# Audio tower on eight cores: keys and values of all pairs in three passes, ten u turned by DMA, matmuls of ones behind the first convolution, all orders remade

### What is the reference?

```python
# tokens: x is (128, 250, 256); conv over pairs of time steps, T = 125, C = 256
fused = einsum("btkc,ock->bto", x.reshape(B, T, 2, C), conv_w) + conv_b
h = layernorm(gelu(layernorm(fused) * g1 + b1 + mean(x over k))) * g2 + b2
# attention, causal, on a = layernorm(h)
scores = a @ qk @ a.T / 16;  h = h + softmax(scores) @ a @ ov
# feed-forward of 1024, weights rounded to -1, 0, 1, activations to 8 bits
q = act_quant(layernorm(h));  u = silu(q @ w_gate.T) * (q @ w_up.T)
h = h + act_quant(u) @ w_down.T
```

### Which lines change?

`hT_hi` and `hT_lo` steps are now there for all eight pairs (before for pairs 0, 1, 2, 6 and 7), so that pairs 3, 4 and 5 get split operands and three products too. TensorE turns u for 10 to 15 (before also for 1, 3, 4 and 6), and the DMA queue for 0 to 9. Behind the convolution of pair 0 come five matmuls of ones. All five lists are in a new order, and steps have changed engine: of VectorE's, one of two `hT_lo`, two of four `norm_a`, two of eight `add_ffn`, `attn_hi:1` and `attn_lo:1`, `copy_v:6` and `q_round:1` have gone, while one `sum_x`, two `norm_3`, `q_int:2`, `copy_qT:7` and `copy_pT:6` have come. ScalarE gets four `u_int`, three `hT_hi` and two `ffn_scale` more and four `copy_uT` fewer. GpSimd gets four `hT_lo` more. The number of buffers is as before.

```diff
 WARMUPS = 12
+KEEP_WARM = 5
@@ def conv(p) on TensorE
                 last.then_inc(signal("conv", p), 1)
+                if not p:
+                    for _ in range(KEEP_WARM):
+                        pe.matmul(gate_ps[:, 0:P], ones[:, :], ones[:, :], start=True, stop=True)
@@ TENSOR_ORDER, its beginning and its end
-    conv:0/2 turn_x:0/1 conv:1/3 turn_x:1/0 conv:2/2 turn_x:2/1 conv:3/3 turn_x:3/0 conv:4/2 weight_total:0/1
-    conv:5/3 turn_h:1/0 turn_x:4/1 conv:6/2 turn_h:0/1 make_aT:1/0 turn_x:5/3 make_v:1/1 make_aT:0/0 make_v:0/1
+    conv:0/2 turn_x:0/3 conv:1/1 turn_x:1/3 conv:2/0 turn_x:2/1 conv:3/2 conv:4/3 turn_x:3/0 conv:5/1 turn_x:4/0
+    weight_total:0/3 turn_h:1/2 turn_h:0/3 conv:6/0 turn_x:5/3 make_aT:1/2 make_aT:0/3 make_v:1/1 turn_h:2/3
...
-    turn_u:10/1 make_up:14 make_gate:15 down:9/0 turn_u:11/1 make_up:15 down:10/2 turn_u:13/1 down:11/0
-    turn_u:12/3 turn_u:14/1 down:13/0 down:12/3 turn_u:15/2 down:14/1 down:15/0
+    make_up:12 make_gate:13 turn_q:7/1 down:7/2 make_up:13 make_gate:14 turn_u:10/0 down:9/3 make_up:14
+    make_gate:15 turn_u:12/1 down:8/2 make_up:15 turn_u:11/0 down:10/1 turn_u:13/3 down:11/2 turn_u:14/1
+    down:13/0 down:12/3 turn_u:15/0 down:14/2 down:15/0
@@ SYNC_ORDER
-    turn_q:2 turn_u:0 turn_q:3 turn_u:2 turn_q:4 turn_q:5 turn_u:5 turn_u:7 turn_u:8 turn_u:9 store:1 store:2
-    store:4 store:0 store:5 store:3 store:6 store:7 store:8
+    turn_q:2 turn_u:0 turn_q:3 turn_q:4 turn_u:1 turn_u:2 turn_q:5 turn_u:3 turn_u:4 turn_u:5 turn_u:6 turn_u:7
+    turn_u:9 turn_u:8 store:3 store:1 store:4 store:0 store:2 store:5 store:6 store:7 store:8
```

More of the change, by code:

```diff
@@ L44 @@
 WARMUPS = 12
+KEEP_WARM = 5
 TENSOR_ORDER = """
-    conv:0/2 turn_x:0/1 conv:1/3 turn_x:1/0 conv:2/2 turn_x:2/1 conv:3/3 turn_x:3/0 conv:4/2 weight_total:0/1
-    conv:5/3 turn_h:1/0 turn_x:4/1 conv:6/2 turn_h:0/1 make_aT:1/0 turn_x:5/3 make_v:1/1 make_aT:0/0 make_v:0/1
-    turn_h:2/0 make_scores:1/2 make_scores:0/0 conv:7/1 turn_p:1/3 make_aT:2/2 turn_x:6/3 turn_p:0/0
-    make_scores:2/2 make_pv:1/0 make_pv:0/3 turn_h:3/2 turn_x:7/1 make_v:2/0 turn_p:2/3 make_aT:3/2 make_v:3/1
-    turn_h:5/0 make_scores:3/2 make_pv:2/3 make_aT:5/0 turn_p:3/1 make_v:5/2 turn_q:0/3 make_scores:5/1
@@ L53 @@
[L53 to L57, removed]
@@ L58 @@
-    turn_u:4/2 make_up:9 make_gate:10 down:3/1 turn_u:6/2 make_up:10 make_gate:11 down:4/1 turn_q:6/2 make_up:11
-    down:5/3 make_gate:12 down:6/2 make_up:12 make_gate:13 turn_q:7/2 down:7/3 make_up:13 make_gate:14 down:8/0
-    turn_u:10/1 make_up:14 make_gate:15 down:9/0 turn_u:11/1 make_up:15 down:10/2 turn_u:13/1 down:11/0
-    turn_u:12/3 turn_u:14/1 down:13/0 down:12/3 turn_u:15/2 down:14/1 down:15/0
+    conv:0/2 turn_x:0/3 conv:1/1 turn_x:1/3 conv:2/0 turn_x:2/1 conv:3/2 conv:4/3 turn_x:3/0 conv:5/1 turn_x:4/0
@@ new lines @@
+    weight_total:0/3 turn_h:1/2 turn_h:0/3 conv:6/0 turn_x:5/3 make_aT:1/2 make_aT:0/3 make_v:1/1 turn_h:2/3
+    make_scores:0/2 conv:7/3 make_aT:2/1 make_v:0/2 make_scores:1/0 turn_p:0/1 make_scores:2/2 turn_x:6/1
+    turn_p:1/3 make_pv:0/0 turn_h:3/3 turn_p:2/1 make_pv:1/2 turn_x:7/3 make_v:2/1 make_aT:3/0 turn_h:5/3
+    make_v:3/2 make_scores:3/0 make_pv:2/3 make_v:5/2 make_aT:5/1 turn_h:4/0 turn_p:3/3 turn_q:0/2
+    make_scores:5/1 make_pv:3/3 make_gate:0 make_aT:4/2 make_up:0 make_v:4/3 make_gate:1 turn_q:1/1 turn_h:6/2
@@ new lines @@
+    make_up:1 make_gate:2 make_scores:4/3 turn_h:7/1 make_up:2 turn_p:5/0 make_gate:3 make_pv:5/1 make_up:3
+    make_gate:4 make_aT:7/2 turn_p:4/3 make_up:4 make_aT:6/0 make_pv:4/2 make_gate:5 make_scores:6/0
+    make_scores:7/2 make_up:5 make_v:6/1 turn_p:6/3 make_gate:6 turn_p:7/0 make_up:6 make_pv:6/3 make_v:7/2
+    make_gate:7 down:0/1 make_up:7 make_gate:8 make_pv:7/3 make_up:8 make_gate:9 down:1/2 make_up:9 make_gate:10
+    down:2/3 down:3/0 make_up:10 turn_q:6/2 make_gate:11 down:4/0 make_up:11 make_gate:12 down:5/0 down:6/2
@@ L62 @@
+    make_up:12 make_gate:13 turn_q:7/1 down:7/2 make_up:13 make_gate:14 turn_u:10/0 down:9/3 make_up:14
+    make_gate:15 turn_u:12/1 down:8/2 make_up:15 turn_u:11/0 down:10/1 turn_u:13/3 down:11/2 turn_u:14/1
+    down:13/0 down:12/3 turn_u:15/0 down:14/2 down:15/0
 """
 VECTOR_ORDER = """
-    bias_parts:0 bias_left:0 bias_middle:0 bias_rest:0 double_ln1:0 sum_x:1 stats_1:0 stats_1:1 moments_1:0
-    scale_1:1 scale_1:0 add_skip:1 add_skip:0 attn_hi:1 attn_lo:1 stats_2:0 stats_1:2 stats_1:3 stats_2:1
@@ L66 @@
[L66 to L94, removed]
+    bias_parts:0 bias_left:0 bias_middle:0 bias_rest:0 double_ln1:0 sum_x:1 stats_1:1 stats_1:0 moments_1:0
@@ new lines @@
+    scale_1:0 scale_1:1 add_skip:0 add_skip:1 stats_2:1 stats_2:0 stats_1:2 moments_2:0 stats_1:3 scale_2:0
+    moments_1:1 scale_1:2 scale_1:3 scale_2:1 add_skip:3 add_skip:2 h_finish:0 stats_1:4 stats_1:5 stats_2:3
+    stats_2:2 moments_1:2 stats_a:1 stats_a:0 scale_1:5 moments_2:1 scale_2:2 scale_2:3 add_skip:5 scale_1:4
+    stats_1:7 add_skip:4 stats_1:6 moments_1:3 center_2:2 moments_a:0 h_finish:1 stats_a:3 stats_a:2 scale_1:6
+    moments_a:1 stats_1:9 stats_1:8 scale_1:7 moments_1:4 shift_2:2 add_skip:6 shift_a:0 add_skip:7 shift_a:1
@@ new lines @@
+    sum_x:4 scale_1:8 scale_1:9 stats_1:11 add_skip:8 weight_mean:0 add_skip:9 stats_1:10 center_2:3 moments_1:5
+    stats_a:4 sum_x:5 stats_a:5 scale_1:10 scale_1:11 shift_2:3 hT_lo:1 weight_steps:0 stats_2:8 stats_1:13
+    moments_a:2 add_skip:11 add_skip:10 weight_round:1 shift_a:2 stats_1:12 stats_2:11 moments_1:6 stats_2:10
+    weight_round:0 moments_2:5 stats_2:9 scale_1:12 moments_2:4 stats_a:7 shift_2:5 neg_max:0 stats_a:6
+    scale_1:13 moments_a:3 weight_round:2 sum_x:6 weight_ternary:1 sum_x:7 stats_1:15 stats_1:14 moments_1:7
@@ new lines @@
+    weight_ternary:0 neg_max:1 scale_1:15 scale_1:14 inv_sum:0 neg_max:2 stats_a:11 add_skip:13 add_skip:12
+    stats_a:10 add_att:0 add_att:1 moments_a:5 stats_3:1 inv_sum:1 stats_3:0 add_att:3 stats_a:8 inv_sum:2
+    add_skip:14 moments_3:0 shift_a:5 stats_a:9 norm_a:11 add_skip:15 add_att:2 moments_a:4 stats_2:12
+    weight_ternary:2 stats_2:13 stats_3:2 stats_3:3 moments_2:6 q_max:0 neg_max:3 q_inv:0 moments_3:1 stats_2:14
+    add_att:5 scale_2:12 stats_2:15 q_scale:0 add_att:4 moments_2:7 stats_3:5 stats_3:4 scale_2:13 shift_3:1
@@ new lines @@
+    moments_3:2 shift_2:7 norm_3:3 h_finish:6 copy_qT:0 norm_3:2 shift_3:2 inv_sum:3 neg_max:5 q_max:1 add_att:6
+    stats_a:13 stats_a:12 stats_3:6 norm_3:5 add_att:7 moments_a:6 q_inv:1 q_max:2 q_scale:1 stats_3:7
+    stats_a:14 q_inv:2 shift_a:6 stats_a:15 inv_sum:5 moments_3:3 moments_a:7 times_up:0 copy_qT:1 u_max:0
+    norm_a:15 times_up:1 q_int:2 u_max:1 times_up:2 neg_max:4 u_top:1 q_max:3 u_top:0 add_att:10 add_att:11
+    u_scale:0 q_inv:3 u_scale:1 times_up:3 stats_3:11 inv_sum:4 stats_3:10 u_max:3 moments_3:5 u_max:2
@@ new lines @@
+    times_up:4 add_att:8 u_top:3 u_top:2 add_att:9 stats_3:8 stats_3:9 norm_3:11 moments_3:4 neg_max:6 u_max:4
+    neg_max:7 u_scale:2 norm_3:9 times_up:5 q_max:4 u_scale:3 copy_pT:6 q_inv:4 u_max:5 inv_sum:6 q_max:5
+    add_att:12 add_att:13 u_top:4 q_inv:5 u_top:5 stats_3:12 times_up:6 stats_3:13 u_max:6 moments_3:6
+    times_up:7 u_scale:4 inv_sum:7 u_scale:5 u_max:7 times_up:8 u_top:7 u_top:6 q_max:6 u_scale:6 u_max:8
+    q_inv:6 times_up:9 stats_3:14 u_max:9 u_scale:7 stats_3:15 u_top:9 times_up:10 moments_3:7 u_max:10
@@ L95 @@
+    u_scale:9 add_ffn:4 u_top:10 shift_3:7 times_up:11 q_max:7 u_top:8 u_scale:10 u_scale:8 q_inv:7 u_max:11
+    times_up:12 copy_qT:7 u_max:12 u_top:11 times_up:13 u_top:12 add_ffn:7 down_step:10 u_scale:12 u_scale:11
+    u_max:13 u_top:13 times_up:14 u_scale:13 u_max:14 u_top:14 down_step:13 u_scale:14 add_ffn:8 down_step:11
+    times_up:15 u_max:15 down_step:14 u_top:15 u_scale:15 u_round:15 down_step:12 add_ffn:12 copy_uT:15
+    add_ffn:14 add_ffn:15
 """
 SCALAR_ORDER = """
-    gelu:0 gelu:1 attn_hi:0 weight_abs:0 weight_abs:1 gelu_sum:4 gelu_sum:5 weight_abs:2 square_2:5 square_2:4
@@ L98 @@
[L98 to L107, removed]
@@ L108 @@
-    copy_uT:6 norm_3:15 norm_3:14 silu:11 copy_qT:6 u_int:7 u_int:8 silu:12 ffn_scale:6 u_int:9 silu:13
-    copy_qT:7 ffn_scale:1 silu:14 ffn_scale:7 copy_uT:10 silu:15 copy_uT:11 copy_uT:13 ffn_scale:11 copy_uT:12
-    copy_uT:14 ffn_scale:13
+    attn_hi:0 gelu:0 attn_hi:1 gelu:1 weight_abs:0 weight_abs:1 gelu_sum:5 gelu_sum:4 square_2:4 square_2:5
+    weight_abs:2 norm_2:4 norm_a:1 norm_2:5 norm_a:3 norm_a:2 norm_a:0 gelu_sum:6 gelu_sum:7 gelu:4 square_2:7
+    square_2:6 copy_hT:1 hT_hi:1 copy_hT:0 hT_hi:0 norm_2:6 norm_2:7 gelu:5 norm_a:5 norm_a:4 copy_aT:0
@@ new lines @@
+    copy_aT:1 copy_hT:2 norm_2:11 hT_hi:2 norm_2:10 copy_v:1 exp:1 exp:0 norm_a:7 copy_aT:2 norm_2:9 norm_2:8
+    copy_v:0 norm_a:6 copy_pT:0 exp:2 exp:3 copy_pT:1 exp:4 exp:5 copy_hT:3 copy_pT:2 hT_hi:3 gelu:6 norm_a:10
+    copy_v:2 norm_3:0 copy_aT:3 copy_hT:5 norm_3:1 hT_hi:5 copy_v:3 gelu:7 exp:7 norm_a:9 norm_a:8 exp:6
```

(33 more changed lines are left out.)

### What did one profiled run look like?

How to read it: one execution, slowest core, us unless ns; L and a number is a source line. 1 busy time by engine, 2 the same in 40 slices (tenths; PEclk the granted TensorE clock), 3 DMA queues, 4 the chain that set the end, 5 groups by cost and what they waited for, 6 DMA issues and landing times.

```text
span 142.3 us, 2982 instructions; the slowest of 8 cores (139.2 to 142.3 us)
## 1 busy us (share of the span) xinstructions
PE 134.7 (95%) x866; PEld 114.4 (80%) x866; DVE 127.3 (89%) x354; ACT 102.8 (72%) x187; POOL 102.2 (72%) x168
## 2 busy tenths in 40 slices
PE   7983999999999999999999999998999999999991
PEld 7953788887889988899878778797887778777991
DVE  5067749999999999999999999999999999999981
ACT  3000100994986897979979999998999999977650
POOL 7027809899779997975995694069688789958840
PEclk9997589999999999999999999999999999999999
DMA  4999999960000000000000020302222040871444
GB/s 109 243 293 308 304 321 320 339 231 7 2 0 0 7 0 2 0 5 0 0 0 2 0 37 5 60 14 44 48 41 58 0 80 0 149 177 42 134 154 149
DMA packets 12761, 13.11 MB, mean 92 GB/s; under 512 B 9221, under 2 KB 9951, under 8 KB 12362
## 3 DMA queue, kind: packets, MB, share of 16 engines
q1 hardware_dynamic: 12694, 12.90, 32.9%
q10 hardware_dynamic: 52, 0.03, 0.1%
HBM read 8.78 MB, written 2.05 MB: 76 GB/s over the span
## 4 chain that ended last, share of the span: by engine, by line
PE 34%; DVE 19%; POOL 19%; issue 12%; ACT 10%; DMA 3%; SPq 1%; DVEq 0%; ACTq 0%; POOLq 0%
PE ring L1322 10%; PE up_ps L1301 7%; PE gate_ps L1301 6%; POOL rstd L482 5%; DVE stats L848 4%; PE ring L1168 4%; POOL rstda L482 4%; DMA bias_c<-in_bias 3%; PE ring L1292 3%; ACT u L718 3%; POOL zx L455 3%; POOL rows L507 2%; POOL rows L502 2%; DVE w_int L815 2%; POOL zx L459 2%
## 5 line engine op out<-in xcount | busy, mean ns | idle before, releaser
L1168 PE MATMUL ring<-conv_sb,xT 128*125 128x256 f32 x128 | 31.7, 403 | 0.1
L1168 PEld LDWEIGHTS ring<-conv_sb,xT 128*125 128x125 f32 x128 | 25.7, 202 | 4.6 <-DMA xT<-in_x_turned 0.5
L482 POOL TENSOR_TENSOR rstd<-mv,neg_half 125x2 f32<-125x2 f32 x22 | 18.4, 842 | 6.0 <-DVE mv L855 5.9
L1070 DVE SCALAR_TENSOR_TENSOR u<-up_ps,step_up,u 125x1024 f32<-125x1024 f32 x16 | 20.3, 1267 | 0.2
L600 ACT ACTIVATE rows<-rows 125x512 f32<-125x512 f32 x6 | 3.8, 631 | 22.8 <-DVE rows L904 22.8
L1076 DVE TENSOR_REDUCE u_max<-u 125x1 f32<-125x1024 f32 x16 | 19.4, 1210 | 0.1
L718 ACT ACTIVATE u<-gate_ps,step_gate 125x1024 f32<-125x1024 f32 x16 | 17.9, 1121 | 1.8 <-PE gate_ps L1301 1.8
L559 POOL TENSOR_SCALAR u<-u,u_scale 125x1024 f32<-125x1024 f32 x15 | 16.7, 1126 | 0.5 <-DVE u_scale L1086 0.4
L1301 PE MATMUL gate_ps<-w_tern,qT 128*125 128x512 bf16 x64 | 16.5, 379 | 0.0
L1301 PE MATMUL up_ps<-w_tern,qT 128*125 128x512 bf16 x64 | 16.4, 379 | 0.0
L1322 PE MATMUL ring<-w_tern,uT 128*125 128x256 bf16 x128 | 16.4, 273 | 0.0
(11 more groups left out here) (147 smaller groups left out, 361.8 us busy)
## 6 DMA issues: line engine op xcount, KB each, us to landing
xT<-in_x_turned SPq DMA_DIRECT2D x7, 500.0 KB, 11.1
out_rows<-rows SPq DMA_DIRECT2D x7, 224.0 KB
...
```

The source lines that it names most:

```text
L482: pool.tensor_tensor(rstd[k][0:T, pair(p)], var_eps[0:T, pair(p)] if squares else mv[k][0:T, pair(p), 1], neg_half[0:T, :], ALU.pow).then_ ...
L1070: dve.scalar_tensor_tensor(out=u[0:T, i % U_BUFS, :], in0=up_ps[0:T, :], scalar=step_up[0:T, i:i + 1], in1=u[0:T, i % U_BUFS, :], op0=ALU. ...
L1168: last = pe.matmul(dst, xT[:, PAIR * p + n, j, :], conv_sb[:, j, :], start=(p == 0 and n == 0 and j == 0), stop=(p > 0 and n == PAIR - 1 a ...
```

### What were the times without the change?

| | before |
|---|---|
| time, median of three runs | 145.43 us (144.78 to 165.7) |
| time of the profiled execution | 144.15 us |
| span of its slowest core (core 3) | 142.3 us |
| spans of the eight cores | 139.2 to 142.3 us |
| busy: PE / DVE / ACT / POOL | 134.7 / 127.3 / 102.8 / 102.2 us |

### What happened to the run time?

The edit cost 4.0% of the run time.

The kernel became slower: 151.01 us (median; 149.85 to 152.05) against 145.47, a ratio of 1.0399 with an interval of 1.0321 to 1.0478. In some executions of every kernel one die or both run at a granted clock of 0.81 to 0.84 and take 11 to 22 us longer (162.86 and 165.7 us here): the medians in this text count them, the ranges, ratios and intervals do not.

The account below looks back on a forecast made before the run. The prediction took TensorE to bound the kernel from 14 us on, VectorE close behind. Savings of 3.6 us plus 1 for the clock, less about half a microsecond of waits, took 4.1 from 145.4: 141.3 us, range 138.8 to 144.6.

Parts of the forecast that it names:

- TensorE bounds the kernel: From 14 us on TensorE is busy nearly throughout; shortening its list shortens the kernel, if VectorE's list shrinks too.
- ScalarE and GpSimd have room at most times: Over the kernel, ScalarE gains 2.6 us of work and GpSimd some 4, and both were said to have room.
- New waits: About half a microsecond taken off the gain, for waits on DMA transposes that take some 3 us each.
- The price of three passes: Keys and values of three pairs: about 1.4 us in three passes against 1.70 in fp32, saving TensorE about 1.8.
- Four fewer u on TensorE: A turned u costs TensorE 0.45 us, so four fewer give 1.8 us.
- VectorE loses 3.4 us of work: Over VectorE's list, by mean durations, steps that go outweigh those that come by some 3.4 us, `attn_hi` and `attn_lo` 2.0.
- The clock: At the first convolution, ones fill 1 us of TensorE's gap; if the clock stays up, the slowest core gains about 1.
- other cores that kept full clock: Whole kernel: such cores already took up to 140.9 us, limiting the slowest core's clock gain to about 1 us.
- The way to the other side: GpSimd's slower splits delay keys and values, TensorE's savings turn idle, a pair reaches gate and up late: 147 us; slower-by-over-2% chance 0.05.

### Why was the prediction wrong?

It forecast 141.3 us, faster by 2.9%; the kernel was slower by 4.0%, above the range, and "slower by over 2%" had been given 0.05.

**The main cause** is that the saved work came back as waiting. From the first turned x to the last down product, an undisturbed core (full clock, no wait for a late transpose) took 126.2 us instead of 123.5. VectorE's own work fell by some 3 us, but it was held 4.6 us behind steps of GpSimd instead of 0.9 and idled 6.4 us instead of 4.2, and TensorE idled 5.1 us instead of 1.2. On three cores, the slowest, one late transposed u added 2 us of waiting and, on the slowest of all, some 2 us at half clock.

What the runs show of its parts:

- Moving the down product that met the late u two steps later took the loss from 4.0% to 2.4 or 2.5% (two runs, 1.0235 and 1.0249), net of what it cost the other cores.
- The three passes for pairs 3, 4 and 5, put alone into the kernel before, cost 1.4%. On an undisturbed core they cost 2.6 us, nearly all of the 2.7 that the whole change costs there. But taken back out of the new lists they gained nothing (1.0243 against 1.0235, with an interval of 1.5% to either side).
- Three VectorE steps that started behind GpSimd cost 1.1 us in the trace. Freed, and with three copies moved that by the trace gave nothing, the kernel was 0.6% faster (1.0190 against 1.0249).
- The remaining 1.9% in the new lists wasn't taken apart.

**"TensorE bounds the kernel", so a shorter list of TensorE shortens it.** This step failed first. TensorE and VectorE were both busy 97% of the time or more from 33 us on, which doesn't say which of them sets the pace. Up to 60 us, TensorE's waits could be shortened by 0.7 us by moving three copies ahead while VectorE's first gate-up product stayed where it was, and freeing three VectorE steps moved that product by 1.1 us. So, ahead of that product, it was VectorE's holds that counted and not those waits of TensorE. At the keys of pairs 3 to 5, with the three passes alone, it was a wait of TensorE, 3.3 us, that moved the same product by 2.6.

**"ScalarE and GpSimd have room at most times".** This is the step that cost most. Their shares, 72% each, say nothing about the moment at which a step is wanted. The split of h is a chain of 0.61 us on ScalarE and 1.24 on GpSimd ahead of the keys, and with the three passes alone TensorE waited 3.3 us for three of them. And GpSimd's time isn't free to VectorE: a GpSimd step that starts first can hold a VectorE step that overlaps it, so that a shift of 0.15 us took 1.09.

**New waits: "about half a microsecond".** The mis-sized term. Idle time of TensorE alone rose by 3.9 us on undisturbed cores, and by 2 more on three others. The prediction looked for waits on DMA transposes alone; over 3 us of the 5.1 were waits for copies out of PSUM that ScalarE made, some of them behind norms in its list, and 0.9 us stood ahead of keys or values in three passes.

**The price of three passes: 1.8 us for three pairs.** Too large. After the change, keys of these pairs took 1.45 to 1.56 us against 1.70 in fp32, and values 1.48 to 1.50 against 1.73, so 1.3 us.

**Four fewer u on TensorE: 1.8 us.** Right as a price: 0.44 us each. But one of the four, sequence 6, landed up to 5.4 us after issue instead of the "some 3 us" that were counted on, and TensorE came to it 3.55 us behind the issue. A step that TensorE had done in its own order at a known price became one whose duration it couldn't absorb.

**VectorE loses 3.4 us of work.** Roughly right: some 3 measured. One of its prices was too high: of the 2.0 us for `attn_hi` and `attn_lo`, 0.8 was no work: on the core that was read, `attn_lo` was held behind a step of GpSimd (1.53 us, against 0.69 on core 4). It was an early sign of the holds.

**The clock: 1 us for the slowest core.** The size is about right, and the way to it was not. Ten records of ones took 1.28 us, and TensorE still idled 1.5 to 2.4 us behind them. The clock did not stay up: four of eight cores had it lowered at the first convolutions before, and four after. What changed is its length: before, the slowest core had it for 6.8 us, and now none for more than 3.4. Before, 6.8 us of it made the stretch 126.6 us and 3.4 us made it 125.2, so the shorter one is worth some 1.4 us, by comparison of cores. The bound that was taken from "other cores that kept full clock", 140.9, belongs to a core that had it lowered; those at full clock took up to 140.7.

**The way to the other side** was described nearly as it happened (GpSimd's splits ahead of the keys, TensorE's savings as idle time, a late arrival at gate and up, 147 us). The three passes alone gave 147.8 and all parts in the old order 147.35. It deserved far more than 0.05: nothing in the trace of before set a bound to it, and it named VectorE, which stood at 99% between 33 and 60 us.

Still open: why some transposes take 5 us; the 1.9% above; and TensorE's own work, which between the same two points fell by 0.4 to 1.3 us rather than the 3.1 of the two prices above.
